# Row maximum over 48 keys for each half of 16 queries, with keys and queries interleaved by group

## The chip, the cores and the metric

One core of a Trainium2 chip. The metric is device time in microseconds (us) of one execution. Engines: PE (TensorE, with its weight loads as PEld), DVE (VectorE), ACT (ScalarE), POOL (GpSimd) and SP, which issues most DMA transfers. About 1% is what a measurement of this kernel can tell from no change.

## The reference, cut to what matters

A transformer layer on 16 sequences of 512 tokens, 128 wide: attention with 16 query heads over 4 key groups of 8 values each, every query seeing its own and the 31 tokens before it, then a mixture of 8 experts, two for each token.

```python
mask = (pos[:, None] >= pos[None, :]) & (pos[:, None] - pos[None, :] < WINDOW)   # WINDOW = 32
scores = jnp.einsum('bhqd,bhkd->bhqk', q, k_full) * scale
scores = jnp.where(mask[None, None], scores, jnp.finfo(scores.dtype).min)
att = jax.nn.softmax(scores, axis=-1)
y = jnp.einsum('bhqk,bhkd->bhqd', att, v_full)
...
x = x + attention(layernorm(x))
x = x + experts(layernorm(x))
```

## The kernel before

64 tiles of 128 tokens pass through a pipeline in steps; at step s each engine works on several tiles, each at a lag (`L_TR` = 8 for the transpose of queries and keys, `L_S` = 9 for the scores, `L_MAX` = 10 for the row maximum, `L_EXP` = 12, `L_PV` = 13). Every engine has its own program in a fixed order; semaphores tie them. After the attention steps (tiles up to about 290 us) the expert blocks run, and the last attention steps are drained between the first of them.

A tile has CH = 4 blocks of WIN = 32 tokens. For a block, the 16 heads are 4 members (j) of 4 groups (g). `tq` holds queries and keys with the head's 8 values spread so that the four groups occupy separate partitions of a 32-row block; DVE's 32 x 32 transpose (line 1018) writes them to `qk`: columns 0 to 127 the queries (order g, q), 128 to 255 the block's own keys (g, k). Two copies on SP (lines 322, 324) put the block before it into columns 256 to 383.

`attend` (lines 623 to 657) forms on PE, in one PSUM bank for each block c (`chb[:, c, :]`), two products. The first, for tile a, has 128 rows (query, group) and 256 columns (two blocks of keys): only for the row maximum. The second, for tile b two steps on, is turned, 256 rows of keys in two halves by 128 columns of queries, and has the maximum subtracted by a product with `selr` (line 648); ACT's exponential (line 436) goes from it to `pT`. Masks are added by a product of `eyes` with `masks` (line 640), 512 columns for both products. With 32 rows each, the four blocks use four row groups of the array.

DVE's `largest` (lines 951 to 954) takes the maximum over 64 keys in each of four groups, two blocks an instruction, into `mx`; PE turns `mx` (line 698) ahead of the same step's `attend`. `weigh_values` (lines 583 to 603) takes 32 columns of `pT` at a time as weights and `vext` as the moving side: 128 rows (group, key) by 36 columns, where the last four are ones, placed by GpSimd (line 1309), that sum up each group. `vext` is filled by four transfers for each sequence (line 332).

The order on DVE in a step: first reduce, second reduce, reciprocal (1000), transpose (1018), values (1024), rotary product (1045), sums (1060), statistics, with routing work between. On PE: transposes (573 to 579), `weigh_values` (599), projection (675), router (684), output (607), turn of the maximum (698), `attend`.

Of the kernel before, what the change touches and what calls it, by code (L numbers as in the profile page):

```python
# [11 lines left out]
ALU = mybir.AluOpType  # L12
# [8 lines left out]
CH = P // WIN  # L21
TPS = SEQ // P
NT = SEQS * TPS
TOK = SEQS * SEQ
QF, KF = HEADS * HD, KV * HD
RF = QF + KF
# [34 lines left out]
MEM = 8  # L61
# [83 lines left out]
def kernel_body(nc, x, w_proj, rope, gain, wo_self, wo_pair, mix_self, mix_pair, w_router,  # L145
                w_gu, w_dn, ident_in, eyes_in, masks_in, selg_in, tri_in, region_in, cells_in, out):
# [7 lines left out]
    with ExitStack() as ctx:  # L154
# [16 lines left out]
        eyes, masks = sb("eyes", [P, P], BF16), sb("masks", [P, 3, 4 * P], BF16)  # L171
        selg, selr = sb("selg", [P, P]), sb("selr", [P, P], F32R)
        tri = sb("tri", [P, 2, P], BF16)
# [96 lines left out]
        for_mask = ((eyes, eyes_in), (masks, masks_in), (selg, selg_in))  # L270
# [21 lines left out]
        def _(sp):  # L292
# [13 lines left out]
            def step(s):  # L306
# [12 lines left out]
                if t is not None:  # L319
                    r = t % 8  # L320
                    sp.wait_ge(tr_ok, t + 1)
                    sp.dma_start(qk[WIN:P, r, 2 * P:3 * P], qk[0:P - WIN, r, P:2 * P]).then_inc(kp_in[r], 16)
                    if t % TPS:
                        sp.dma_start(qk[0:WIN, r, 2 * P:3 * P], qk[P - WIN:P, r - 1, P:2 * P]).then_inc(kp_in[r], 16)

                q = group(s, L_XT + 2)
                if q is not None:
# [3 lines left out]
                    for g in range(KV):  # L331
                        sp.dma_start(vext[g * WIN:(g + 1) * WIN, q % 2 * TPS:(q % 2 + 1) * TPS, :,
                                          g * HD:(g + 1) * HD],
# [227 lines left out]
        def _(pe):  # L561
# [21 lines left out]
            def weigh_values(t):  # L583
# [5 lines left out]
                for j, half in ((j, half) for j in range(J) for half in range(2)):  # L589
                    for c in range(CH):  # L590
# [5 lines left out]
                        else:  # L596
                            values = vext[:, t % 8, c - 1, :] if c else vext[:, t % 8 - 1, CH - 1, :]
                        at, row, col = half * P + j * WIN, c * WIN, j * VX
                        last = nc.tensor.matmul(pv[row:row + WIN, col:col + VX],  # L599
                                                pT[:, t % 4, c, at:at + WIN], values,  # L600
# [22 lines left out]
            def attend(s):  # L623
# [9 lines left out]
                lo, hi = 0 if a is not None else 2 * P, 4 * P if b is not None else 2 * P  # L633
                for c in range(CH):
                    form = 0
                    if c == 0 and a is not None and a % TPS == 0:
                        form = 1
                    if c == 0 and b is not None and b % TPS == 0:
                        form = 2
                    last = nc.tensor.matmul(chb[:, c, lo:hi], eyes[rows[c], :], masks[rows[c], form, lo:hi],  # L640
                                            start=True, stop=False, skip_group_check=True)
                if a is not None:
                    for c in range(CH):
# [782 lines left out]
def _constants():  # L1426
# [16 lines left out]
    for g in range(KV):  # L1443
        selg[:, g, g] = 1
# [35 lines left out]
```

## Time and profile before

| | us |
|---|---|
| median of three runs | 542.0 (538.56 to 544.37) |
| profiled execution | 544.89 |
| its span | 543.1 |
| busy: PE, PEld | 479.6, 423.8 |
| busy: DVE, ACT, POOL | 420.0, 369.7, 344.9 |
| granted TensorE clock, mean | 0.966 of 2.4 GHz |

The span is from the first to the last instruction. PE's busy time contains pipelined, overlapping matmuls. A 4-byte matmul runs as two passes, so that counts of matmuls in the profile are doubled for those. Shares over the whole span mix the attention stage with the experts'; rows by stretch tell them apart.

### The profile page before, as it was taken

What the parts mean: (1) busy time and instruction counts of PE and PEld (TensorE: products, weight loads), DVE (VectorE), ACT (ScalarE), POOL (GpSimd) and SP (SyncE); (2) the same over time, 40 slices, a digit from 0 to 9 for tenths busy, and PEclk for the clock granted to TensorE, in tenths of its full rate; (3) what the DMA queues carried; (4) which work ended last, traced back from release to release, by engine and by line L of the source; (5) the groups of instructions that cost most, each with busy time, mean ns of one, the idle gap of its engine ahead of it and who ended that gap; (6) DMA issues with size and microseconds to landing.
All of it is one profiled execution on the core that took longest, in us unless ns stands there. A gap on an engine that the chain in (4) does not pass through costs nothing. (4 is left out here: it accounts for less than half of the span.)

```text
span 543.1 us, 25617 instructions
## 1 busy us (share of the span) xinstructions
PE 479.6 (88%) x8607; PEld 423.8 (78%) x8607; DVE 420.0 (77%) x1702; ACT 369.7 (68%) x1170; POOL 344.9 (64%) x536
## 2 busy tenths in 40 slices
PE   2798999879998789998987798999999999999990
PEld 1476777667777677777765598999999999999990
DVE  5777899979999999999999654477766555666664
ACT  4465787667777677777754688777776667777760
POOL 3332233776778767787774756877755777674674
PEclk9998999989999999999999579999999999999996
DMA  8233333343333322222232323446555556665553
GB/s 241 57 84 74 79 80 64 107 104 81 74 83 80 78 48 56 61 61 56 55 68 67 103 83 113 117 136 164 159 151 149 151 153 180 164 180 143 158 136 98
DMA packets 126319, 58.31 MB, mean 107 GB/s; under 512 B 54000, under 2 KB 121712, under 8 KB 126192
## 3 DMA queue, kind: packets, MB, share of 16 engines
q1 hardware_dynamic: 117424, 38.99, 29.0%
q0 software_dynamic: 8192, 16.79, 11.4%
q8 instruction: 73, 1.20, 1.0%
q10 hardware_dynamic: 576, 0.88, 0.5%
q14 instruction: 54, 0.44, 0.3%
HBM read 28.11 MB, written 24.58 MB: 97 GB/s over the span
## 5 line engine op out<-in xcount | busy, mean ns | idle before, releaser
L1314 POOL DMA_INDIRECT expert_in<-xn,slot_r x128 | 126.6, 989 | 70.9 <-DVE slot_r L936 45.7
L1376 POOL DMA_INDIRECT ga<-expert_out,row_all x128 | 121.9, 953 | 60.8 <-issue 40.0
L741 PE MATMUL chb<-xbT,wcur 128*128 128x128 f32 x1144 | 154.4, 279 | 0.0
L741 PEld LDWEIGHTS chb<-xbT,wcur 128*128 128x128 f32 x1144 | 142.4, 196 | 0.0
L436 ACT ACTIVATE pT<-chb 128x512 f32<-128x512 f32 x128 | 76.6, 599 | 75.6 <-PE chb L653 50.5
L1267 DVE TENSOR_TENSOR hT<-sil,chb 128x256 f32<-128x256 f32 x143 | 60.0, 420 | 69.6 <-ACT sil L526 68.8
L543 ACT COPY wcur<-wgu 128x512 f32 x143 | 90.0, 629 | 6.0 <-issue 5.6
L953 DVE TENSOR_REDUCE mx<-chb 128x8 f32<-128x512 f32 x128 | 85.9, 679 | 8.1 <-PE chb L653 7.8
L526 ACT ACTIVATE sil<-chb 128x256 f32<-128x256 f32 x143 | 54.9, 384 | 53.3 <-PE chb L741 49.4
L599 PEld LDWEIGHTS pv<-vext,pT 128*32 128x32 f32 x3968 | 45.0, 111 | 22.3 <-issue 11.8
L599 PE MATMUL pv<-vext,pT 128*32 128x36 f32 x3968 | 53.7, 202 | 9.0 <-ACT pT L436 7.4
L1340 POOL TENSOR_TENSOR tq<-t,rr 128x128 f32<-128x128 f32 x64 | 26.9, 420 | 47.4 <-issue 43.0
L766 PE MATMUL pp<-wdn,hT 128*128 x288 | 46.0, 283 | 1.1 <-DVE yb L1274 0.6
L675 PE MATMUL pp<-wp,xyT 128*128 128x192 f32 x128 | 40.5, 401 | 6.7 <-DVE t L1045 2.7
L766 PE MATMUL pv<-wdn,hT 128*128 x284 | 43.6, 276 | 1.0 <-DVE hT L1267 0.9
L653 PE MATMUL chb<-qk 32*128 32x128 f32 x1024 | 42.7, 279 | 0.7 <-issue 0.7
L644 PE MATMUL chb<-qk 32*128 32x256 f32 x512 | 41.9, 399 | 0.0
L758 PE MATMUL tp<-ident,xb 128*128 128x128 f32 x143 | 40.0, 280 | 1.8 <-ACT xbT L531 1.4
L766 PEld LDWEIGHTS pp<-wdn,hT 128*128 128x128 f32 x288 | 38.2, 193 | 3.6 <-issue 3.3
L653 PEld LDWEIGHTS chb<-qk 32*128 32x128 f32 x1024 | 37.5, 195 | 2.3 <-issue 1.1
L766 PEld LDWEIGHTS pv<-wdn,hT 128*128 128x128 f32 x284 | 37.3, 191 | 1.6 <-issue 1.6
L531 ACT COPY xbT<-tp 128x128 f32<-128x128 f32 x143 | 37.2, 260 | 1.4 <-PE tp L758 1.3
(141 smaller groups left out, 1014.0 us busy)
## 6 DMA issues: line engine op xcount, KB each, us to landing
xb<-expert_in SPq DMA_DIRECT2D x143, 64.0 KB
expert_out<-yb SPq DMA_DIRECT2D x71, 128.0 KB
xa<-x SPq DMA_DIRECT2D x16, 256.0 KB
out<-oo SPq DMA_DIRECT2D x31, 128.0 KB
qk<-qk SPq DMA_DIRECT2D x64, 48.0 KB
wgu<-w_gu SPq DMA_DIRECT2D x16, 128.0 KB
expert_in<-xn,slot_r POOLq DMA_INDIRECT x128
ga<-expert_out,row_all POOLq DMA_INDIRECT x128
```

What stands on the lines that cost most here:

```text
L436: nc.scalar.activation(pT[:, t % 4, two, :], chb[:, two, 2 * P:4 * P], ACT.Exp).then_inc(exp_ok, 1)
L526: nc.scalar.activation(sil[:, b % 2, :], chb[:, b % 4, 0:FF], ACT.Silu).then_inc(sil_ok, 1)
L543: nc.scalar.copy(wcur[:, b % 3, :], wgu[:, e, :]).then_inc(wcur_ok, 1)
L599: last = nc.tensor.matmul(pv[row:row + WIN, col:col + VX], pT[:, t % 4, c, at:at + WIN], values, start=(half == 0), stop=(half == 1 or first),
L644: last = nc.tensor.matmul(chb[:, c, 0:2 * P], qk[rows[c], a % 8, 0:P], qk[rows[c], a % 8, P:3 * P], start=False, stop=(b is None), skip_gr ...
L653: last = nc.tensor.matmul(chb[:, c, (2 + half) * P:(3 + half) * P], qk[rows[c], b % 8, (1 + half) * P:(2 + half) * P], qk[rows[c], b % 8, ...
L741: last = nc.tensor.matmul(chb[:, b % 4, n * P:(n + 1) * P], wcur[:, b % 3, n * P:(n + 1) * P], xbT[:, b % 4, :], start=True, stop=True)
L766: last = nc.tensor.matmul(dn_ps[b % 2][:, 0:DIM], hT[:, b % 4, k * P:(k + 1) * P], wdn[:, e, k, :], start=(k == 0), stop=(k == 1))
L953: nc.vector.tensor_reduce(mx[:, t % 4, 2 * pair:2 * pair + 2, 0:KV], src, AX.XY, ALU.max, negate=True).then_inc(max_ok, 1)
L1267: nc.vector.tensor_tensor(hT[:, b % 4, :], sil[:, b % 2, :], chb[:, b % 4, FF:2 * FF], ALU.mult).then_inc(hT_ok, 1)
L1314: nc.gpsimd.indirect_dma_start(xs_dram, bass.IndirectOffsetOnAxis(ap=slot_r[:, q % 4, 2 * v + k:2 * v + k + 1], axis=0), xn2[:, t % 16, :] ...
L1376: nc.gpsimd.indirect_dma_start(ga[:, t % 8, j, :], None, ys_dram[0:blocks * P, :], bass.IndirectOffsetOnAxis(ap=row_all[:, t, j:j + 1], ax ...
```

## The change

Queries, own keys and the keys of the block before are now ordered (token, group), in `qk` as A_Q = 0, A_PREV = 128, A_CUR = 256. So 16 queries of a block are 64 adjacent rows, and the keys that they can see (16 of them see at most 48) are 192 adjacent columns: the first half takes columns 0 to 191 of the 256, the second 64 to 255. The first product is made for each half in an array tile of 32 rows by 64 columns, into columns 0 to 191 of the bank, and the maximum runs over 48 keys at a step of four columns. The transpose writes in steps of four columns; the weights of `weigh_values` are every fourth column of `pT`; the value rows and the ones go to partitions g, g + 4, ..., and the ones are copied from a small new constant, `owner`. Masks have two forms instead of three.

```diff
-                for c in range(CH):
-                    form = 0
...
-                    last = nc.tensor.matmul(chb[:, c, lo:hi], eyes[rows[c], :], masks[rows[c], form, lo:hi],
-                                            start=True, stop=False, skip_group_check=True)
+                halves = [(c, h, slice(h * SEG, (h + 1) * SEG)) for c in range(CH) for h in range(2)]
+                if b is not None:
+                    for c in range(CH):
+                        form = 1 if c == 0 and b % TPS == 0 else 0
+                        last = nc.tensor.matmul(chb[:, c, 2 * P:4 * P], eyes[rows[c], :], masks[rows[c], form, 2 * P:4 * P],
+                                                start=True, stop=False, skip_group_check=True)
                 if a is not None:
-                    for c in range(CH):
-                        last = nc.tensor.matmul(chb[:, c, 0:2 * P], qk[rows[c], a % 8, 0:P], qk[rows[c], a % 8, P:3 * P],
-                                                start=False, stop=(b is None), skip_group_check=True)
+                    for c, h, own in halves:
+                        form = 1 if c == 0 and a % TPS == 0 else 0
+                        nc.tensor.matmul(chb[own, c, 0:NEAR], eyes[rows[c], own], masks[rows[c], form, h * SEG:h * SEG + NEAR],
+                                         start=(b is None), stop=False, tile_position=(c * WIN, h * SEG),
+                                         skip_group_check=True)
+                    for c, h, own in halves:
+                        at = A_PREV + h * SEG
+                        last = nc.tensor.matmul(chb[own, c, 0:NEAR], qk[rows[c], a % 8, A_Q + h * SEG:A_Q + (h + 1) * SEG],
+                                                qk[rows[c], a % 8, at:at + NEAR],
+                                                start=False, stop=(b is None), tile_position=(c * WIN, h * SEG),
+                                                skip_group_check=True)
...
-                src = chb[:, 2 * pair:2 * pair + 2, 0:2 * P].rearrange("p c (h g k) -> p c g h k", h=2, g=KV)
-                nc.vector.tensor_reduce(mx[:, t % 4, 2 * pair:2 * pair + 2, 0:KV], src, AX.XY, ALU.max,
+                src = chb[:, 2 * pair:2 * pair + 2, 0:NEAR].rearrange("p c (k g) -> p c g k", g=KV)
+                nc.vector.tensor_reduce(mx[:, t % 4, 2 * pair:2 * pair + 2, 0:KV], src, AX.X, ALU.max,
                                         negate=True).then_inc(max_ok, 1)
...
-                    nc.vector.transpose(qk[:, t % 8, 0:2 * P], tq[:, t % 4, 0:2 * P]).then_inc(tr_ok, 1)
+                    turned = qk[:, t % 8, :].rearrange("p (a z) -> p a z", a=3)[:, 0:3:2, :]
+                    nc.vector.transpose(turned.rearrange("p a (q i) -> p a i q", i=KV),
+                                        tq[:, t % 4, 0:2 * P].rearrange("p (a i q) -> p a i q", a=2, q=WIN))\
+                      .then_inc(tr_ok, 1)
...
-                        at, row, col = half * P + j * WIN, c * WIN, j * VX
+                        at, row, col = half * P + j, c * WIN, j * VX
...
-                                                pT[:, t % 4, c, at:at + WIN], values,
+                                                pT[:, t % 4, c, at:(half + 1) * P:J], values,
...
-                        sp.dma_start(vext[g * WIN:(g + 1) * WIN, q % 2 * TPS:(q % 2 + 1) * TPS, :,
-                                          g * HD:(g + 1) * HD],
+                        sp.dma_start(vext[g:P:KV, q % 2 * TPS:(q % 2 + 1) * TPS, :, g * HD:(g + 1) * HD],
...
-            for g in range(KV):
-                nc.gpsimd.memset(vext[g * WIN:(g + 1) * WIN, :, :, KF + g], 1.0).then_inc(c_mem, 1)
-            nc.gpsimd.memset(qk[0:WIN, :, 2 * P:3 * P], 0.0).then_inc(c_mem, 1)
+            pool.wait_ge(c_mask, len(for_mask) * 16)
+            nc.gpsimd.tensor_copy(vext[:, :, :, KF:].rearrange("p t c g -> p (t c) g"),
+                                  owner[:, :].unsqueeze(1).to_broadcast([P, 8 * CH, KV])).then_inc(c_mem, 1)
+            nc.gpsimd.memset(qk[0:WIN, :, A_PREV:A_PREV + P], 0.0).then_inc(c_mem, 1)
```

The order on PE around one `attend` in the middle of the attention stage, before (from the turn of the maximum to the next step's first transpose; the last number of a row says how many alike):

```order
L698 MATMUL tp<-ident,mx 128x128
L640 MATMUL chb<-masks,eyes 128x512 x4
L644 MATMUL chb<-qk 128x256 x4
L648 MATMUL chb<-stm,selr 128x256 x4
L653 MATMUL chb<-qk 128x128 x8
L573 MATMUL tp<-ident,xh 128x128
```

The same place now:

```order
L705 MATMUL tp<-ident,mx 128x128
L640 MATMUL chb<-masks,eyes 128x256 x4
L645 MATMUL chb<-masks,eyes 64x192 x8
L650 MATMUL chb<-qk 64x192 x8
L656 MATMUL chb<-stm,selr 128x256 x4
L661 MATMUL chb<-qk 128x128 x8
L576 MATMUL tp<-ident,xh 128x128
```

The mask is in two pieces, the product for the maximum is in eight, and 20 matmuls have become 32; what stands ahead and behind is the same.

GpSimd's first work, before (up to its work on the first tile; in brackets the semaphores that it waits for):

```order
L1306 MEMSET vext 128x1152
L1309 MEMSET vext 32x32 [waits ones_ok]
L1309 MEMSET vext 32x32 x3
L1310 MEMSET qk 32x8x128
L1324 ISA
L1324 TENSOR_TENSOR t<-t 128x80 [waits t12_ok,const_mem]
```

And now:

```order
L1316 MEMSET vext 128x1152
L1319 COPY vext<-owner 128x32x4 [waits const_mask,ones_ok]
L1321 MEMSET qk 32x8x128
L1335 ISA
L1335 TENSOR_TENSOR t<-t 128x80 [waits t12_ok,const_mem]
```

The copy waits for constants that come by DMA, and the fill of `qk` and the first tile stand behind it.

## Rows read from the trace of the kernel before

**Rows 1.** Stretches of the run: busy us (and instructions) of each engine, clock, DMA.

```profile
core 0: us, PE busy (x) PEld busy (x) DVE busy (x) ACT busy (x) POOL busy (x), PEclk, DMA share, GB/s
20.00:120.00 100.00, 88.34 (x2250) 71.62 (x2247) 85.23 (x340) 66.95 (x244) 44.83 (x109) 0.97 0.37 83
120.00:280.00 160.00, 145.75 (x4029) 119.97 (x4031) 154.29 (x685) 118.72 (x418) 119.85 (x220) 1.00 0.30 66
```

**Rows 2.** Group of the reduce in 20 to 120 us: busy us, mean ns | idle before.

```profile
L953 DVE TENSOR_REDUCE mx<-chb 128x8 f32<-128x512 f32 x47 | 31.1, 683 | 7.5 <-PE chb L653 7.2
```

**Rows 3.** Groups by line and shape, 120 to 280 us: busy us, mean ns | idle before.

```profile
L953 DVE TENSOR_REDUCE mx<-chb 128x8 f32<-128x512 f32 x76 | 51.4, 677 | 3.5 <-PE chb L653 3.5
L599 PEld LDWEIGHTS pv<-vext,pT 128*32 128x32 f32 x2391 | 27.0, 110 | 14.5 <-ACT pT L436 7.1 <-issue 6.7
L653 PE MATMUL chb<-qk 32*128 32x128 f32 x608 | 24.0, 269 | 0.6 <-issue 0.6
L644 PE MATMUL chb<-qk 32*128 32x256 f32 x304 | 23.3, 376 | 0.0
L1018 DVE STREAM_TRANSPOSE qk<-tq 128x256 f32<-128x256 f32 x38 | 16.5, 434 | 1.9 <-POOL tq L1343 1.9
L1340 POOL TENSOR_TENSOR tq<-t,rr 128x128 f32<-128x128 f32 x37 | 15.6, 423 | 2.8 <-issue 1.8
L644 PEld LDWEIGHTS chb<-qk 32*128 32x128 f32 x304 | 15.2, 184 | 0.5
L1060 DVE TENSOR_REDUCE ss<-sq 128x20 f32<-128x160 f32 x36 | 10.6, 294 | 0.0
```

**Rows 4.** Waits in 120 to 280 us: of DVE, and PE's for the copied keys.

```profile
DVE mx L953 <- PE chb L653: 3.5, 3, 2.9
DVE qk L1018 <- POOL tq L1343: 1.9, 9, 0.6
DVE rec L1000 <- PE pv L599: 1.0, 1, 1.0
DVE t L1045 <- ACT vtok L484: 0.2, 1, 0.2
...
PE chb L640 <- DMA qk<-qk: 1.9, 4, 0.9
```

**Rows 5.** One step on DVE in order of time: start us, us, what.

```profile
227.32 0.68 DVE L953 TENSOR_REDUCE mx<-chb 128x8 f32<-128x512 f32 x1
...
228.30 0.42 DVE L1018 STREAM_TRANSPOSE qk<-tq 128x256 f32<-128x256 f32 x1
...
230.66 0.67 DVE L953 TENSOR_REDUCE mx<-chb 128x8 f32<-128x512 f32 x1
```

**Rows 6.** The same step on PE (passes of one line merged).

```profile
228.32 0.40 PE L640 MATMUL chb<-masks,eyes 32*128 32x512 bf16 x4
228.55 0.60 PE L644 MATMUL chb<-qk 32*128 32x256 f32 x8
228.79 0.47 PE L648 MATMUL chb<-stm,selr 32*128 32x256 f32 x4
229.09 0.61 PE L653 MATMUL chb<-qk 32*128 32x128 f32 x16
229.64 0.33 PE L573 MATMUL tp<-ident,xh 128*128 128x128 f32 x1
229.80 0.27 PE L576 MATMUL tp<-ident,y 128*128 128x128 f32 x1
229.91 0.27 PE L579 MATMUL tp<-ident,xn 128*128 128x128 f32 x1
230.11 0.77 PE L599 MATMUL pv<-vext,pT 128*32 128x36 f32 x64
230.81 0.43 PE L675 MATMUL pp<-wp,xyT 128*128 128x192 f32 x1
```

**Rows 7.** GpSimd's line 1367 by shape: runs of four, two and one element.

```profile
L1367 POOL TENSOR_TENSOR past<-past 128x384 f32<-128x384 f32 x1 | 1.0, 987 | 0.1
...
L1367 POOL TENSOR_TENSOR past<-past 128x192 f32<-128x192 f32 x1 | 0.5, 507 | 0.1
...
L1367 POOL TENSOR_TENSOR past<-past 128x96 f32<-128x96 f32 x1 | 0.4, 355 | 0.1
```

**Rows 8.** The key copies on SP in the step of rows 5.

```profile
228.75 0.51 SPq L322 DMA_DIRECT2D qk<-qk  x1
229.31 0.60 SPq L324 DMA_DIRECT2D qk<-qk  x1
```

**Rows 9.** What PE waited for ahead of lines 640 and 599, whole run: us, times.

```profile
  DMA qk<-qk: 9.8, 11
...
  ACT pT L436: 16.9, 19
  issue: 12.7, 64
```

**Rows 10.** The start, in order of time.

```profile
1.87 0.75 POOL L1309 MEMSET vext<- 32x32 f32 x4
2.67 0.94 POOL L1310 MEMSET qk<- 32x1024 f32 x1
2.83 0.48 SPq L276 DMA_DIRECT2D selg<-selg_in  x1
...
9.77 0.30 ACT L517 CAST selr<-selg 128x128 fp32r<-128x128 f32 x1 [0.30 <-DMA selg<-selg_in]
...
10.47 0.35 POOL L1324 TENSOR_TENSOR t<-t 128x80 f32<-128x80 f32 x1 [6.86 <-DVE t L1045]
...
11.81 0.24 POOL L1343 TENSOR_TENSOR tq<-t,rr 128x32 f32<-128x32 f32 x1
...
13.63 0.44 DVE L1018 STREAM_TRANSPOSE qk<-tq 128x256 f32<-128x256 f32 x1
```

## What the change is forecast to do

> **What bounds the kernel now.** I read the table of stretches first [rows 1]. All 64 tiles take their row maximum in the attention stage, which these two stretches make up nearly alone. In 120 to 280 us, VectorE (DVE) is busy for 154.29 of 160 us and TensorE (PE) for 145.75. The reduce of line 953 ran 76 times there, two for a tile, so 38 tiles passed [rows 3]: 4.21 us a tile, of which DVE works 4.06 and PE 3.84. In 20 to 120 us, 47 reduces ran [rows 2], some 24 tiles (4.2 us each) with DVE at 3.6 and PE at 3.7; neither is full. After it the experts run, and nothing of the change is left there.
>
> The waits of DVE in the full stretch say the same [rows 4]: it waited 3.5 us for scores, 1.9 us for GpSimd's product, 1.0 us for the value sums. In one step on DVE [rows 5] a reduce ends at 228.00, and the next tile's first one starts at 230.66, after 2.66 us of other work. PE in that step [rows 6] starts the mask at 228.32 and its next transposes at 229.64, so the next scores lie ready nearly a microsecond before DVE takes them. DVE sets the pace, PE is 0.37 us a tile behind it. ScalarE, with 118.72 of 160 us [rows 1], is further off.
>
> **The reduce.** It read 512 elements of PSUM in 677 ns [rows 3]; it will read 384. The reduce of line 1060 reads 160 elements in 294 ns, so an element costs (677 - 294) / 352 = 1.09 ns, and 384 take 677 - 128 x 1.09 = 538 ns. Two a tile save 0.28 us. That supposes that a key 16 bytes after the last (four groups interleaved) costs what a neighbour costs; no longer row of DVE has such a step. The nearest is on GpSimd, line 1367 [rows 7]: 384 and 192 elements in runs of four and two take 987 and 507 ns, so 2.5 ns each and 27 ns fixed; the 96 single elements, 64 bytes apart, should take 267 and took 355, a third more. On the reduce, a third of 384 x 1.09 = 419 ns is 138 ns, which is the whole gain. Doubled, the far bound, it is 419 ns more, and a tile is 0.56 us dearer than before. Below, nothing: the fixed part and one element at a time stay. I take no surcharge: the only row with such a step is of an engine that spends 2.5 ns on an element anyway and does not read PSUM, so it is far from this one. The third and the doubling get their chances below.
>
> **The transpose.** Line 1018 writes 256 elements in 434 ns [rows 3], and now each lands 16 bytes after the last. It is bounded by nothing below (the count stays) and by 256 x 1.09 = 279 ns above; the third would be 93 ns. I take 0, for the same reason as at the reduce, and keep 0.28 us a tile as bound. Its end also releases SP's two copies of the keys (0.51 and 0.60 us to issue [rows 8]), for which PE's next mask waits: 9.8 us in 11 waits over the whole run [rows 9], 1.9 us in the full stretch [rows 4]. A slower transpose and a shorter step both eat that margin; with a pitch down by 0.16 us I put no more than 0.5 us in all on it, inside the rounding of the sum.
>
> **The scores on PE.** Before, one mask matmul of 512 columns and one product of 256 for each of four row groups, side by side. The price of a column comes from durations [rows 3]: line 644 with 256 columns takes 376 ns and line 653 with 128 takes 269, so 0.84 ns a column and pass, and a 4-byte product is two passes. The bf16 mask streams one column in 0.42 ns. Leaving: 512 x 0.42 = 0.21 us and 2 x 256 x 0.84 = 0.43 us. Coming: a mask of 256 columns (0.11), one of 192 in eight array tiles of 32 x 64 (0.08), the product in the same eight tiles (2 x 192 x 0.84 = 0.32), and two changes of the array's tile shape, in and out. A change is seen at lines 579 to 599 [rows 6]: 128 columns take 0.11 us from 229.80 to 229.91, but the next start comes 0.20 us later, so 0.09 to 0.10 each. Net: 0.11 + 0.08 + 0.32 + 0.20 - 0.64 = +0.07 us a tile. It supposes that the two halves of 64 output rows run side by side. Row groups do: eight passes of line 644 and four of 648 fit between 228.55 and 229.09 [rows 6], where the eight alone, in a row, would need 8 x 256 x 0.84 = 1.7 us. Column groups do at line 599: 64 passes of 36 columns from 230.11 to 230.81, less 0.10 for the change, are 37 ns for a set of four, where one alone streams 36 x 0.84 = 30 ns. Both kinds at once no row shows. If the halves follow each other, 0.40 us is added. The longer attend stands ahead of the transposes and line 599 in PE's order; DVE waits for those sums, with the slack above.
>
> **The weights of line 599.** They are now every fourth column of pT, 16 bytes apart. Loads of 32 columns take 110 ns and of 128 columns 184 ns [rows 3], 0.77 ns a column, so 25 ns for 32, and four run beside each other under a set of 37 ns. Bounds: no change; or the four load in turn, 4 x 25 = 100 ns a set, 16 sets x 63 ns = 1.0 us a tile. I take no change: a load has 12 ns to spare before a set gets longer. The Trainium skill (SBUF — State Buffer, the note on cachelines under Door 1) speaks against this: a line is 16 bytes, needs at least two hits to hide its access, and PSUM's line is 8 bytes. By that rule the step of 16 bytes is punished at the load, the reduce and the transpose alike. No row here shows it on these engines.
>
> **What lies beside.** At the start GpSimd swaps four fills (0.75 us) for one copy of 128 elements (0.42 us, as line 1340 [rows 3]) that must wait for the mask constants. The last of these landed at about 9.77 us, and one more small load now goes out behind it, 0.48 us of issue later [rows 10]. The copy and the fill of 0.94 us then end near 9.77 + 0.48 + 0.42 + 0.94 = 11.6 instead of 3.6, so line 1324 starts at 11.6 instead of 10.47. The first transpose takes its result at 13.63, while it was ready at 12.05: 1.1 us of delay vanishes in 1.6 us of slack. Without that cover it would cost 1.1 us once. The value transfers stay four a group; PE never waited for them at line 599 by name [rows 9], so their new partitions cost nothing up to the step or two of lead they have.
>
> **The sum.** In the full stretch DVE falls from 4.06 to 3.78 us a tile, PE rises from 3.84 to 3.91 and becomes the longer. Today the longer engine fills 96.4% of the step; at the same share the pitch is 3.91 / 0.964 = 4.05. 38 tiles x 0.16 = 6.0 us. Before 120 us, with both engines waiting, I count a third of DVE's 0.28 for 22 tiles: 2.0 us. Together 8.0 us off the profiled execution's 544.9 (span 543.1 and 1.8 around it): 536.9. That execution lies 2.9 us above the median 542.0, so **534 us**.
>
> **Rivals.**
> 1. *The steps of 16 bytes eat the gain.* With a third on reduce and transpose, DVE is at 4.06 - 0.28 + 0.28 + 0.09 = 4.15 us a tile, pitch up 0.09: 38 x 0.09 = +3 us, 545; with a part of it, anything from 538. For it speaks the GpSimd row; against it, that DVE takes 1.09 ns for an element where GpSimd takes 2.5. By the Trainium skill's note on cachelines (SBUF — State Buffer, Door 1) this or rival 2 would be the case.
> 2. *Slower: the strided weights.* Place: line 599. PE passes DVE's old 4.06 once a set is (4.06 - 3.91) / 16 = 9 ns longer. In turn (63 ns) PE needs 4.92, the pitch is 5.1, and 62 tiles x 0.9 us make 598; sets of 50 ns give 4.12, pitch 4.27, +4 us: 546. Middle about 565.
> 3. *Slower: the reduce doubles.* DVE 4.06 + 0.56 = 4.62, pitch 4.79, 62 x 0.58 = +36 us: 578.
> 4. *The halves follow each other on PE.* 3.91 + 0.40 = 4.31, pitch 4.47, +16 us: 558.
> That the halves' reduce is not shorter at all is rival 1.
>
> **Chances.** Forecast 0.42, rival 1 0.27, rival 2 0.16, rival 3 0.10, rival 4 0.05. 1% of 542 (5.4 us) is about what a measurement can tell from no change. The forecast's own range is 528 (the whole 0.28 us gained by every tile, 17 us, less a few for PE) to 539; four fifths of it lie below 536.6, and a sliver of rival 1, so faster 0.37; same is the rest of it and most of rival 1, 0.28; slower 0.35. The range of all runs from 528 to 570, which leaves out rival 3, the upper part of rival 2 and the lowest of the forecast.
>
> **What the new profile would show.** Reduce near 538 ns (676 is rival 1, 950 rival 3); transpose at 434 or more; loads at 110 ns and 64 passes of values in 0.7 us (rival 2: over 0.9); from the mask's start to the next transposes 1.39 us instead of 1.32 (rival 4: 1.8); DVE below 94% in the full stretch, with waits for PE in the place of its work. I am wrong if the reduce does not shorten, or if it does and the pitch stays at 4.2, DVE then waiting for PE or for the keys' copies.

## The result, and the profile after

The changed kernel takes 557.3 us (median of 10 runs, 554.4 to 562.0), the kernel before 541.5 us in the same series (10 runs, 538.6 to 544.6): a ratio of 1.030, 95% interval [1.026, 1.034]. The forecast was 534 us; the time lies inside the range of 528 to 570, on the other side of no change. The profiled execution spans 555.2 us, 12.1 more than the one before.

Where is the loss? The two rows below are the reduce's own, of the kernel before and of the changed one: shortest, median and longest duration in ns, then the start of the first and of the last.

```profile
L953 DVE TENSOR_REDUCE mx<-chb x128: 656/680/693, 17.9 to 286.4; 128x8 f32<-128x512 f32 x128
```

```profile
L960 DVE TENSOR_REDUCE mx<-chb x128: 524/551/562, 17.6 to 298.3; 128x8 f32<-128x384 f32 x128
```

Both start at the same time, and from the last reduce to the end it is 256.7 us before and 256.9 after. So the experts lose nothing, the later start of GpSimd is hidden, and all 12 us are lost in the attention stage, in which every reduce became shorter by 130 ns.

The stretches of the changed kernel, which answer to [rows 1]:

```profile
20.00:120.00 100.00, 93.91 (x2501) 70.97 (x2493) 80.22 (x319) 64.36 (x233) 37.99 (x97) 0.98 0.33 73
120.00:280.00 160.00, 155.43 (x4366) 121.99 (x4365) 145.41 (x658) 113.44 (x403) 118.47 (x217) 1.00 0.31 69
```

The columns are those of [rows 1]. In 120 to 280 us PE is now the full engine (155.43 of 160 us, 145.75 before), VectorE has 14.6 us free. The groups by form of that stretch, which answer to [rows 3]:

```profile
L602 PE MATMUL pv<-vext,pT 128*32 128x36 f32 x2232 | 45.2, 230 | 3.7 <-ACT pT L439 3.6
...
L602 PEld LDWEIGHTS pv<-vext,pT 128*32 128x32 f32 x2232 | 40.6, 156 | 10.5 <-issue 5.9 <-ACT pT L439 4.2
L960 DVE TENSOR_REDUCE mx<-chb 128x8 f32<-128x384 f32 x72 | 39.4, 547 | 1.3 <-PE chb L661 1.2 <-issue 0.2
L1026 DVE STREAM_TRANSPOSE qk<-tq 128x256 f32<-128x256 f32 x36 | 22.9, 636 | 0.9 <-POOL tq L1354 0.8
```

72 reduces are 36 tiles, a pitch (time for one tile) of 4.44 us where it was 4.21. PE works 155.43 / 36 = 4.32 us a tile, more than the whole step took before. The reduce takes 547 ns (677 before), the transpose 636 (434), a load of the strided weights 156 (110). VectorE's waits have changed sides as well; against [rows 4] it waits for the value sums, 9.6 us in place of 1.0 (us, times, longest):

```profile
DVE rec L1007 <- PE pv L602: 9.6, 18, 1.2
```

One step on PE in order of time, which answers to [rows 6]:

```profile
221.10 0.29 PE L640 MATMUL chb<-masks,eyes 32*128 32x256 bf16 x4
221.32 0.29 PE L645 MATMUL chb<-masks,eyes 32*64 32x192 bf16 x8
221.43 0.51 PE L650 MATMUL chb<-qk 32*64 32x192 f32 x16
221.86 0.39 PE L656 MATMUL chb<-stm,selr 32*128 32x256 f32 x4
222.09 0.61 PE L661 MATMUL chb<-qk 32*128 32x128 f32 x16
222.63 0.33 PE L576 MATMUL tp<-ident,xh 128*128 128x128 f32 x1
...
223.11 1.39 PE L602 MATMUL pv<-vext,pT 128*32 128x36 f32 x64
224.43 0.59 PE L682 MATMUL pp<-wp,xyT 128*128 128x192 f32 x2
```

From the mask to the next transposes it is 1.53 us (1.32 before), and from the first values to the projection 1.32 (0.70 before). These two steps lie far apart in their values: over all tiles with 64 passes in 120 to 280 us, the passes took 0.78 us before and 1.20 now in the median, 0.90 and 1.28 on average. Last, the issue of one value transfer on SyncE (SP) over the whole run, before and after:

```profile
L332 SPq DMA_DIRECT2D vext<-v_rows x64: 484/493/1794, 23.9 to 281.5; - x64
```

```profile
L336 SPq DMA_DIRECT2D vext<-v_rows x64: 632/634/1729, 23.1 to 294.2; - x64
```

So five durations moved: the reduce down, and four others up that the forecast had at nothing or little. Which of them the time shows is a question for the chip.

### The profile page after: what moved, and what is told of

Same layout as the page of the kernel before. It is cut to its first block and busy times, and to the rows that moved or that the text cites. A ratio compares the mean times of both kernels' runs of the same rounds, so it can differ in the third digit from the quotient of the medians.

```text
span 555.2 us, 27648 instructions
## 1 busy us (share of the span) xinstructions
PE 506.9 (91%) x9623; PEld 435.6 (78%) x9623; DVE 418.2 (75%) x1702; ACT 370.0 (67%) x1170; POOL 345.6 (62%) x533
## 3 DMA queue, kind: packets, MB, share of 16 engines
q0 software_dynamic: 8192, 16.79, 10.9%
q8 instruction: 81, 1.33, 1.1%
## 5 line engine op out<-in xcount | busy, mean ns | idle before, releaser
L602 PEld LDWEIGHTS pv<-vext,pT 128*32 128x32 f32 x3968 | 71.4, 156 | 19.0 <-issue 10.3
L602 PE MATMUL pv<-vext,pT 128*32 128x36 f32 x3968 | 79.2, 231 | 6.9 <-ACT pT L439 6.3
L960 DVE TENSOR_REDUCE mx<-chb 128x8 f32<-128x384 f32 x128 | 70.2, 550 | 9.2 <-PE chb L661 8.0
L1026 DVE STREAM_TRANSPOSE qk<-tq 128x256 f32<-128x256 f32 x64 | 40.1, 626 | 1.4 <-POOL tq L1354 1.0
L661 PE MATMUL chb<-qk 32*128 32x128 f32 x1024 | 40.5, 276 | 0.0
L452 ACT COPY xyT<-tp 128x384 f32<-128x384 f32 (+2 forms) x78 | 32.6, 418 | 7.0 <-PE tp L582 3.8
```

Of the source, the lines that this page charges most:

```text
L602: last = nc.tensor.matmul(pv[row:row + WIN, col:col + VX], pT[:, t % 4, c, at:(half + 1) * P:J], values, start=(half == 0), stop=(half == ...
L960: nc.vector.tensor_reduce(mx[:, t % 4, 2 * pair:2 * pair + 2, 0:KV], src, AX.X, ALU.max, negate=True).then_inc(max_ok, 1)
```

## Experiments

A ratio is always to the kernel before on the same chip, with its 95% interval. Traces give durations and waits; times go by the ratios, because executions of one kernel already spread over some 6 us.

**The weights of line 599, strided: w16 and w8.** The kernel before with

```diff
-                        at, row, col = half * P + j * WIN, c * WIN, j * VX
+                        at, row, col = half * P + j, c * WIN, j * VX
...
-                                                pT[:, t % 4, c, at:at + WIN], values,
+                                                pT[:, t % 4, c, at:(half + 1) * P:J], values,
```

and in w8 the same with a step of two columns.

> The kernel before, in which line 599 alone reads its 32 weight columns four apart (16 bytes) instead of side by side; the columns then belong to other queries, so the output is a permutation of what it should be. Theory (the strided weights are what made the change slower): loads of line 599 go from 110 to about 156 ns, its 64 passes from 0.70 to 1.3 us, PE's busy time from 3.84 to about 4.45 us a tile in 120 to 280 us; time +20 to +30 us, ratio 1.04 to 1.055. Rival (the two changes of tile shape and the exposed loads in attend, +0.21 us a tile, made it slower): line 599 stays near 0.7 us and the ratio near 1.00.

> As w16, but with the columns two apart (8 bytes); again a permutation of the queries. If every element that is not beside its neighbour is charged: as w16, 1.3 us for the 64 passes, ratio near 1.04. If two of a 16-byte line are enough: loads 110 ns, 0.70 us, ratio 1.00. In between, a load of about 130 ns.

Measured: 1.000 [0.997, 1.004] for w16 and 1.000 [0.997, 1.003] for w8. In 120 to 280 us the loads of w16 by form, its stretch, and the loads of w8:

```profile
L599 PEld LDWEIGHTS pv<-vext,pT 128*32 128x32 f32 x2360 | 41.9, 156 | 10.0 <-issue 5.9 <-ACT pT L436 3.9
```

```profile
120.00:280.00 160.00, 152.99 (x3967) 131.28 (x3959) 153.96 (x683) 116.44 (x408) 121.60 (x221) 1.00 0.30 67
```

```profile
L599 PEld LDWEIGHTS pv<-vext,pT 128*32 128x32 f32 x2360 | 27.2, 111 | 12.6 <-issue 7.0 <-ACT pT L436 5.0
```

A step of 16 bytes lengthens a load as in the changed kernel, one of 8 bytes does not. The expected 1.04 to 1.055 did not come, though the 64 passes take 1.20 us in the median of w16's tiles, as in the changed kernel. PE's busy time rose by only 7.2 us over 38 tiles, to 152.99 / 38 = 4.03 us a tile, and VectorE, with 153.96 us, stayed the longer engine. In the kernel before the same 64 passes of line 599 stand at 0.77 us in half of the steps and at more in the others:

```profile
221.58 1.14 PE L599 MATMUL pv<-vext,pT 128*32 128x36 f32 x64
```

**The transpose alone: tr16.**

```diff
-                    nc.vector.transpose(qk[:, t % 8, 0:2 * P], tq[:, t % 4, 0:2 * P]).then_inc(tr_ok, 1)
+                    nc.vector.transpose(qk[:, t % 8, 0:2 * P].rearrange("p (a q i) -> p a q i", a=2, i=KV),
+                                        tq[:, t % 4, 0:2 * P].rearrange("p (a i q) -> p a i q", a=2, q=WIN))\
+                      .then_inc(tr_ok, 1)
```

> The kernel before, in which the transpose alone writes its columns four apart (16 bytes), so that queries and keys take part in other places of their block (the output is not the reference's). Theory: line 1018 goes from 434 to about 636 ns, DVE from 4.06 to 4.26 us a tile, and as DVE sets the pace of this kernel, +0.2 us for about 60 tiles: +8 to +13 us, ratio 1.015 to 1.025. Rival (PE alone decides, the transpose's surcharge is hidden): ratio 1.00.

Measured: 1.011 [1.007, 1.015], with the transpose at 637 ns:

```profile
L1018 DVE STREAM_TRANSPOSE qk<-tq 128x256 f32<-128x256 f32 x38 | 24.2, 637 | 1.8 <-POOL tq L1345 1.8
```

About 6 us for 64 x 0.20 = 13 us of work: half of it shows in the time, less than the 1.015 that was expected at least.

**Weights packed again in the changed kernel: pack.** The exponentials are written back in the old order, with four instead of two on ScalarE for a tile.

```diff
-                nc.scalar.activation(pT[:, t % 4, two, :], chb[:, two, 2 * P:4 * P], ACT.Exp).then_inc(exp_ok, 1)
+                for c in (2 * pair, 2 * pair + 1):
+                    last = nc.scalar.activation(pT[:, t % 4, c, :].rearrange("p (h j q) -> p h j q", h=2, j=J),
+                                                chb[:, c, 2 * P:4 * P].rearrange("p (h q j) -> p h j q", h=2, j=J),
+                                                ACT.Exp)
+                last.then_inc(exp_ok, 1)
```

> The changed kernel, in which ACT writes the exponentials back into the order of the kernel before (it reads PSUM four columns apart, one block an instruction, four instructions for two), so that line 602's weights lie side by side again; output as the reference's. Theory: 64 passes back to 0.70 us, loads 110 ns, PE from 4.32 to 3.7 us a tile; DVE with its transpose of 636 ns then sets the pace at 4.04 us of work: 540 to 546 us, ratio to before 0.995 to 1.01. ACT, with two more instructions a tile, +0.4 us on 3.15, stays below. Rival (the tile shapes in attend): stays at 1.03.

Measured: 1.020 [1.011, 1.028]. Beside the shorter reduce the strided weights thus cost about 1% (the two intervals overlap a little), but most of the loss stays, against an expected 0.995 to 1.01, with neither engine full:

```profile
120.00:280.00 160.00, 144.70 (x4339) 108.78 (x4332) 144.07 (x650) 116.40 (x470) 117.32 (x215) 0.98 0.30 66
```

PE's own longest wait in this stretch stands at the first values of a group, four times, for no engine that the profile names:

```profile
PE pv L605 <- issue: 7.2, 4, 2.2
```

That pointed to the value transfers, but doesn't show it.

**The value transfers: vx4, and sent earlier.** The edit of vx4, and the one of order that the kernels named early share (the block of the transfers moves ahead of the key copies in SyncE's step):

```diff
-                        sp.dma_start(vext[g * WIN:(g + 1) * WIN, q % 2 * TPS:(q % 2 + 1) * TPS, :,
-                                          g * HD:(g + 1) * HD],
+                        sp.dma_start(vext[g:P:KV, q % 2 * TPS:(q % 2 + 1) * TPS, :, g * HD:(g + 1) * HD],
```

> The kernel before with one edit: each of the four value transfers of a group writes every fourth partition of vext, as in the changed kernel, in place of 32 neighbouring ones (the value rows then stand beside the wrong keys). Transfer theory: in the trace of the changed kernel SyncE takes 632 ns for one such issue where it took 493, the four stand in a row behind the key copies, and the first values of a group wait for the last of them; so each group starts 4 x 0.14 = 0.56 us later, or more if landing is slower too, 16 groups, +9 us: 548 to 553, ratio 1.012 to 1.020. Rival (the lead of the transfers hides it, and what the kernel with packed weights still loses is PE's tile-shape changes and the transpose): 542, ratio 1.00.

> The kernel before with one edit: in SyncE's step the four value transfers stand ahead of the two key copies, which wait for VectorE's transpose, so they leave about 4 us earlier. Transfer theory: PE stands idle for 0.55 us on average ahead of the first values of a group, and if the transfers end last there, most of this goes: up to 16 x 0.5 = 8 us, 534 to 538, ratio 0.987 to 0.995. Rival (ScalarE's exponentials end last there, or the transfers have a lead): 542, ratio 1.00.

> The changed kernel with the same edit of order in SyncE's step. Transfer theory: the wait at the first values of a group goes and PE's own 4.32 us a tile is left as the bound, with a pitch of 4.33 to 4.38 in place of 4.44: 550 to 553, ratio to the kernel before 1.015 to 1.021. Rival (transfers hidden): 557, ratio 1.03.

> The changed kernel with the exponentials written back in the order of before (packed weights) and the same edit of order in SyncE's step. Transfer theory: neither engine is full there (DVE 4.00, PE 4.02 us a tile, pitch 4.44), so without the wait for the transfers the pitch falls to 4.15 to 4.25: 538 to 544, ratio 0.993 to 1.004. Rival (the rest of the loss is PE's added shape changes and the slower transpose, at whatever place): 553, ratio 1.02.

Measured: vx4 1.014 [1.009, 1.020]; before_early 1.004 [1.001, 1.008]; after_early 1.030 [1.021, 1.038]; pack_early 1.029 [1.023, 1.034]. The partitions cost what was expected. Sending earlier gives nothing back, against what was expected of all three kernels. The wait ahead of a group's first values does vanish there. In 20 to 300 us of the kernel before PE has this row, and before_early has none for line 599:

```profile
PE pv L599 <- ACT pT L436: 7.4, 9, 1.4
```

A wait for several semaphores stands under the name of the one that came last by the profile; so this one, named after ScalarE, will in the main have been for the values. But in SyncE's order the key copies now stand behind the transfers, and PE waits for those: 8.9 us in after_early where it was 4.0, 9.2 in pack_early where it was 3.9, and in before_early, where it was 8.8:

```profile
PE chb L640 <- DMA qk<-qk: 11.0, 11, 2.4
```

**Is it SyncE's time, or the partitions? vx4_early and fifth.** The first joins the two edits above, the second sends one more ordinary transfer a group to a buffer that nobody reads (PE's wait for the values counts it too):

```diff
+                    wait(sp, v_in, q * (KV + 1) * 16)
+                    sp.dma_start(spare[0:WIN, :, :, :], src[:, :, :, 0:HD]).then_inc(v_in, 16)
                     for g in range(KV):
```

> The kernel of vx4 with the value transfers ahead of the key copies in SyncE's step. If vx4 loses 1.4% because the first values of a group wait for the last transfer, this takes it back: ratio 1.000 to 1.005, as before_early. If it loses because SyncE is kept 0.56 us longer in each group and the key copies behind the transfers are late, it stays: 1.012 to 1.018, with PE's waits for the key copies up.

> The kernel before with one transfer more a group: the value rows of the first key/value group are also sent, ahead of the four, to a spare buffer in neighbouring partitions that nobody reads; PE's wait counts it. It costs SyncE 0.5 us a group, about what the every-fourth partitions cost there (4 x 0.14 us), and 16 KB of traffic. Theory (issue time on SyncE lands on the path): ratio 1.010 to 1.016, as vx4's 1.014. Rival (the partitions themselves are slow, in landing or by collisions with other writes): 1.000 to 1.005.

Measured: vx4_early 1.011 [1.006, 1.015], fifth 1.008 [1.006, 1.011]. In vx4_early PE's wait for the key copies in 20 to 300 us is the longest of these traces:

```profile
PE chb L639 <- DMA qk<-qk: 13.7, 12, 2.0
```

So 0.52 us more of ordinary issue a group (the median of the added transfer) costs 0.8%, 4.5 us or 0.28 us a group; the 0.56 us of vx4 cost 7.7 us, 0.48 a group. SyncE's time shows wherever it stands, behind the key copies or ahead of them. That the fifth transfer fell below its theory's 1.010 leaves open whether the scattered partitions also land later; the two intervals overlap.

Part of such a loss can also be TensorE's clock. In the kernel before, PE stands still for 2.84 us ahead of 117.14 us, for a key copy. From 117 to 120 us its granted clock is then 0.50, which is 1.2 GHz, and from the mask to the next transposes it takes 2.46 us in place of 1.32. On average over its runs vx4 was granted 0.961 of the full clock, and the kernel before 0.971 in the same series. By these figures (an estimate: 3.9% of 544 us less 2.9% of 538) up to some 6 us of vx4's loss can be the slower clock that followed its waits. The changed kernel was granted 0.971, as much as the kernel before in any series (0.967 to 0.971), so its own loss isn't from the clock. No run separates clock and issue time.

**The gain without its price: red384.** Only the reduce is shortened, to 24 of each 32 keys. The probabilities are the same, as a softmax may subtract any shift near the maximum, but it isn't the row maximum any more.

```diff
-                src = chb[:, 2 * pair:2 * pair + 2, 0:2 * P].rearrange("p c (h g k) -> p c g h k", h=2, g=KV)
+                src = chb[:, 2 * pair:2 * pair + 2, 0:2 * P].rearrange("p c (h g k) -> p c g h k", h=2, g=KV)[:, :, :, :, 0:24]
```

> The kernel before with one edit: the row maximum reads 24 of each 32 keys, 384 elements in place of 512, and nothing else changes (a softmax may subtract any shift near the maximum). This is the gain alone, without its costs. The prediction's reading (VectorE sets the pace): 0.28 us less a tile on VectorE, PE at 3.84 becomes the longer, pitch 4.21 to about 4.0, 62 tiles: 530 to 534, ratio 0.980 to 0.987. Rival (the step is a chain through PE, ScalarE, VectorE and the transfers, and no engine's busy time alone sets it): under 3 us, ratio 0.995 to 1.00.

Measured: 0.985 [0.980, 0.990], 8 us off. The reduce reads runs of 24 neighbours here and takes 544 ns, against 547 in the changed kernel with 16 bytes between keys:

```profile
L953 DVE TENSOR_REDUCE mx<-chb 128x8 f32<-128x384 f32 x76 | 41.4, 544 | 2.6 <-PE chb L653 2.1 <-issue 0.4
```

**Everything but the halves on PE: all_but_pe.** The edits of red384, tr16, w16 and vx4 in one kernel.

> The kernel before with the shorter row maximum of red384 and all three 16-byte or every-fourth steps of the changed kernel together (transpose, weights of line 599, partitions of the value transfers); only the scores on PE stay whole (places of keys are mixed, so the output is another). Theory of steps: alone they measured 1.011, 1.000 and 1.014, and the weights cost something once others are late: 1.02 to 1.03, nearly all of the change's loss. Rival (the halves on PE cost most of it): 1.00 to 1.01, with the reduce's gain taking the steps' cost back.

Measured: 1.015 [1.011, 1.019]. The three address steps take the short maximum from 0.985 to 1.015. Alone they gave 1.011, 1.000 and 1.014, with the 0.985 a product of 1.010; so they nearly add up, and the time lies just under the expected 1.02 to 1.03. PE is again as busy as in w16; the 0.5% above the product is likely the strided weights, which isn't shown:

```profile
120.00:280.00 160.00, 152.19 (x3867) 130.40 (x3863) 146.87 (x667) 116.77 (x411) 121.46 (x221) 1.00 0.30 66
```

**The order of the halves: after_first and pack_first.** In the changed kernel and in pack, the eight 32 x 64 tiles are moved ahead of the mask of the transposed scores, behind work in another tile shape (their start and stop flags follow, which is left out here):

```diff
-                if b is not None:
-                    for c in range(CH):
-                        form = 1 if c == 0 and b % TPS == 0 else 0
-                        last = nc.tensor.matmul(chb[:, c, 2 * P:4 * P], eyes[rows[c], :], masks[rows[c], form, 2 * P:4 * P],
-                                                start=True, stop=False, skip_group_check=True)
                 if a is not None:
...
+                if b is not None:
+                    for c in range(CH):
+                        form = 1 if c == 0 and b % TPS == 0 else 0
+                        last = nc.tensor.matmul(chb[:, c, 2 * P:4 * P], eyes[rows[c], :], masks[rows[c], form, 2 * P:4 * P],
+                                                start=True, stop=False, skip_group_check=True)
```

> The changed kernel with the order of PE's attend turned: the eight 32 x 64 tiles of the halves come first, so that the change into them stands where a change was anyway, behind the transposes or the projections, and one change of the array's tile shape goes. Theory (each change exposes about 0.1 us and PE is the bound): 0.1 us a tile off attend's 1.53 and off the pitch, ratio 1.018 to 1.024. Rival (the cost lies in the eight tiles themselves): 1.028 to 1.032.

> The changed kernel with two of its costs taken away: the exponentials are written back in the order of before (packed weights, at the price of four instead of two exponentials a tile on ScalarE), and the halves come first in attend (one tile-shape change less). If the parts add, 1.020 (pack) less 0.9% (after_first against the changed kernel): 1.008 to 1.014; what is then left is transpose and value transfers (1.011 and 1.014) less the short maximum (0.985). If PE was no longer the bound once the weights were packed: 1.018 to 1.022.

Measured: after_first 1.021 [1.017, 1.025], pack_first 1.020 [1.015, 1.025]. A step of pack_first on PE, and the first values of a group a little earlier (56 passes instead of 64):

```profile
206.19 0.73 PE L605 MATMUL pv<-vext,pT 128*32 128x36 f32 x56 [2.44 <-issue]
...
207.93 0.29 PE L643 MATMUL chb<-masks,eyes 32*64 32x192 bf16 x8
208.03 0.51 PE L648 MATMUL chb<-qk 32*64 32x192 f32 x16
208.47 0.29 PE L655 MATMUL chb<-masks,eyes 32*128 32x256 bf16 x4
208.51 0.37 PE L659 MATMUL chb<-stm,selr 32*128 32x256 f32 x4
208.72 0.61 PE L664 MATMUL chb<-qk 32*128 32x128 f32 x16
209.26 0.33 PE L579 MATMUL tp<-ident,xh 128*128 128x128 f32 x1
```

From 207.93 to 209.26 it is 1.33 us, as before the change (1.32): moving the halves to the front takes back 0.20 of the 0.21 us that they had added. Nearly all of it is the mask of the transposed scores: it stood alone for 0.22 us (221.10 to 221.32), and here the next line starts 0.04 us behind it (208.47 to 208.51). In the changed kernel, where PE is full, that is worth 0.9%. With packed weights it is worth nothing: PE then stands 2.44 us at the values. SyncE had issued the four transfers of that group until 202.80:

```profile
199.81 2.99 SPq L336 DMA_DIRECT2D vext<-v_rows  x4
```

The sum of parts for pack_first (1.011) was missed by 1%; the time is the one expected if PE was no longer the bound. Candidates for what is left are the two extra exponentials a tile on ScalarE and the clock (0.959 on average, 0.968 for the kernel before in the same series); neither was tried.

**The same idea with other addresses: runs16b_first.** Columns in the order (half, group, 16 tokens), so that transpose and reduce run over 16 neighbours, the weights are neighbours, and the halves come first; the price is eight value transfers a group, four of them ahead of the key copies. The masks, the ones and the queries of the second product follow the new order, which is left out here.

```diff
-                src = chb[:, 2 * pair:2 * pair + 2, 0:NEAR].rearrange("p c (k g) -> p c g k", g=KV)
-                nc.vector.tensor_reduce(mx[:, t % 4, 2 * pair:2 * pair + 2, 0:KV], src, AX.X, ALU.max,
+                src = chb[:, 2 * pair:2 * pair + 2, 0:NEAR].rearrange("p c (s g k) -> p c g s k", s=3, g=KV)
+                nc.vector.tensor_reduce(mx[:, t % 4, 2 * pair:2 * pair + 2, 0:KV], src, AX.XY, ALU.max,
...
+                            at = h * SEG + g * HALF
+                            sp.dma_start(vext[at:at + HALF, q % 2 * TPS:(q % 2 + 1) * TPS, :, g * HD:(g + 1) * HD],
```

> The same idea as the changed kernel with the columns ordered (half, group, 16 tokens): the reduce reads 384 elements in runs of 16, the transpose writes runs of 16, the weights of the values are neighbours, the value transfers go to 16 neighbouring partitions each, eight a group (four of them ahead of the key copies), and the halves of the scores come first in PE's order, so one tile-shape change is saved. Theory of steps: reduce 547, transpose 434 to 480, weight loads 111 ns; VectorE 3.8 and PE 3.95 us a tile, pitch 4.05 to 4.2: 532 to 542, ratio 0.985 to 1.00. Rival (the halves on PE set the loss): 1.01 to 1.02.

Measured: 1.012 [1.008, 1.017], a miss. The durations came as expected, and both engines have room:

```profile
L1034 DVE STREAM_TRANSPOSE qk<-tq 128x256 f32<-128x256 f32 x37 | 16.1, 435 | 2.9 <-POOL tq L1362 2.8
```

```profile
120.00:280.00 160.00, 143.96 (x4559) 110.77 (x4559) 145.56 (x676) 117.27 (x416) 121.98 (x223) 0.98 0.31 68
```

What lost was in the main waiting: 9.6 us ahead of the values for nothing named (0.8 in the kernel before) and 10.9 for the key copies (8.8), in 20 to 300 us. The granted clock was lower too, 0.960 on average against 0.967.

```profile
PE chb L646 <- DMA qk<-qk: 10.9, 10, 2.3
PE pv L608 <- issue: 9.6, 9, 2.1
```

**Faster than both: red384_two, red256, red256_two.** red256 reads only the row's own 32 keys; the kernels named two send two of the four value transfers ahead of the key copies and two behind.

```diff
+                    for g in range(KV // 2):
+                        sp.dma_start(vext[g * WIN:(g + 1) * WIN, q % 2 * TPS:(q % 2 + 1) * TPS, :,
...
-                    for g in range(KV):
+                    for g in range(KV // 2, KV):
```

> red384 with two of the four value transfers ahead of the key copies in SyncE's step and two behind. If the wait for the value transfers holds the short maximum back (PE stands 6.5 us at the values with no engine named) and the key copies aren't delayed by only two of them: 0.975 to 0.982. If order in SyncE's step only moves the wait, as before_early says: 0.983 to 0.988.

> As red384, but the maximum reads only the 32 keys of the row's own window, 256 elements (the shift is then the largest of those; the probabilities are the same but for rounding). VectorE loses another 0.28 us a tile and comes to about 3.5 us, far below PE's 3.84. If PE and the waits now set the step, little more is won: ratio 0.975 to 0.985. If VectorE still set it: 0.97.

> red256 and red384_two together: the maximum over the row's own 32 keys, and two of the four value transfers ahead of the key copies. If the transfers' order only moves the wait: 0.977 to 0.981, as red256. If VectorE's slack lets the earlier values through: 0.970 to 0.976.

Measured: red384_two 0.983 [0.978, 0.987], red256 0.979 [0.976, 0.983], red256_two 0.973 [0.969, 0.977], 525.3 us. The second 0.28 us off the reduce brings less than the first, probably as PE and the waits then hold the step. Whether the order of the transfers adds to it isn't settled: nothing can be seen at 384 elements, and at 256 the intervals touch. These two maxima are a shift, not the row maximum, and would need a bound on the scores to be used.

## Why the prediction was wrong

Its sum had one gain and a set of zeros. The gain was right in its mechanism: 538 ns forecast for the reduce, 547 measured, and red384 shows that a shorter reduce alone brings 8 us. That the forecast also said 8 is in part luck: its 8.0 had 0.07 us more on PE in it, which red384 has not, and without that the same sum gives about 10.6. Rivals 1 and 3 (a third more, double) did not come for the reduce. Four other steps failed.

- The transpose: *"I take 0, for the same reason as at the reduce"*. It measured +202 ns, inside the bound of 279 and twice the third of rival 1; alone it costs 1.1%. Writing to a 16-byte step was priced together with reading from one, and the two turned out unlike.
- The weights of line 599: *"I take no change: a load has 12 ns to spare before a set gets longer."* The 64 passes grew from 0.78 to 1.20 us in the median, 26 ns for each of the 16 sets of four, inside the bound. Rival 2 had the right row, but its deciding point was wrong: 9 ns more a set were to make the kernel slower, and 26 ns alone cost nothing (w16). Beside the other edits it does show: about 1% between pack and the changed kernel.
- The scores on PE: *"Net: 0.11 + 0.08 + 0.32 + 0.20 - 0.64 = +0.07 us a tile."* Net was +0.21. That the halves run side by side was right (rival 4, 1.8 us, did not come), and what comes was priced well: 0.71 us forecast, 0.76 measured from the first mask to line 656. What leaves was priced too high: 0.64 were taken off, but in [rows 6] it is 0.47 us from the mask to line 648, which starts while line 644 still runs; 0.07 of the difference came back behind that (line 648 to 653 took 0.30 us, 656 to 661 takes 0.23). And the place was not looked at: between mask and scores the first mask stands alone for 0.22 us. With the halves in front it is 1.33 us in all; the place costs 0.9%.
- The value transfers: *"PE never waited for them at line 599 by name [rows 9], so their new partitions cost nothing up to the step or two of lead they have."* Their issue went from 493 to 634 ns on SyncE, and vx4 costs 1.4%, the largest of the parts tried alone. How that divides into issue, landing and clock is open, and so is how much of it the changed kernel pays, whose PE waits less (4.0 us for the key copies, 8.8 before). The working looked for a transfer by name in [rows 9], while the wait for one probably stood there under ScalarE's name. And a queue's time was taken as free because the one consumer had a lead; the key copies stand in the same queue.

Then the sum's last step, *"Today the longer engine fills 96.4% of the step; at the same share the pitch is 3.91 / 0.964 = 4.05."* PE did become the longer one, but with 4.32 us a tile in place of 3.91, and by the same rule that makes 4.48, near the 4.44 measured. So the term that failed most is PE's work, by the weights and the scores above. The rule itself holds here and not in general, as it treats the step as bound by one engine's work: pack's PE works 144.70 / 36 = 4.02 us a tile, and its pitch is 4.44 as well. 0.2 us more on VectorE shows by half, 0.5 more a group on SyncE by half or more. In all: short maximum 0.985, with the address steps 1.015, with the halves in front 1.021, and in the place that the change gives them 1.030. The hidden start was right.

## What to carry to other kernels

Before an interleaved layout is chosen, price each of its other users on its own: the write that makes it, the weights that are loaded from it, and the transfers that fill the partitions that go with it; a queue's issue time counts for all that stands in that queue. Try the gain alone first (a kernel that only shortens the operation): it tells what the step can give, here 1.5%, and so what the layout may cost. And where an array's tile shape is changed, put the odd shape where a change stands anyway.

## What the runs showed of the hardware

- With four-byte elements 16 bytes apart, a weight load of 32 columns took 156 ns in place of 110 and a transpose that writes 256 elements 636 in place of 434; 8 bytes apart the load took 111. VectorE's reduce of 384 elements from PSUM took 547 ns at a step of 16 bytes and 544 in runs of 24. The Trainium skill (SBUF — State Buffer, the note on cachelines under Door 1) asks for two hits on each 16-byte line: the load agrees, at 8 bytes with two of them and at 16 with one, and so does the transpose at 16. Its sentence that four fp32 can be strided for free does not agree with 156 and 636 ns, and the measurement decides. The PSUM line of 8 bytes, of which it says that it slows matmuls, did not show on VectorE's reduce.
- A change of the array's tile shape cost by its place: 0.20 us a tile more between the mask and the scores, where the mask could no longer lie beside other work, than behind a change that stands there anyway. The Trainium skill (TensorEngine Tiling (Array Packing), Key Properties) says that switching the mode drains the engine; PE's weight loads agree, with 0.28 us without a load ahead of line 656 (and as much behind the halves in pack_first):

```profile
221.86 0.19 PEld L656 LDWEIGHTS chb<-stm,selr 32*128 32x128 f32 x4 [0.28 <-issue]
```

- One issue on SyncE took 634 ns for 32 partitions four apart and 493 for 32 neighbours, with the same bytes.
- A wait of TensorE can cost more than its length: in the kernel before, behind 2.84 us of standing still, the granted clock was 0.50 (1.2 GHz) from 117 to 120 us, and the scores took 2.46 us in place of 1.32.
